# Sum and layer norm ahead of attention: from blocks of four sequences to one sequence at a time in a ring

## What was changed

The sum and the norm are done for one sequence at a time, in a ring of four places (`xr`); the norm is written back in place, TensorE transposes from the ring and the residual is read from it, so GpSimd's copy is gone. Sequences 0 and 1 are settled ahead of the loop; within it sequence n+2 is settled while n is in its slots: sum and statistics on VectorE in slot 1, mean and variance in slot 3, the reciprocal root on GpSimd in slot 4 (an add and a power of -0.5 in place of ScalarE's square root and VectorE's reciprocal), the shift on VectorE in slot 7, the norm on ScalarE in slot 8. There is one loop of four rounds on ScalarE and VectorE in place of two of two; at its end it settles sequences that are not there, for which the accumulators get three spare sequences of zeros. The norm behind attention takes its root on GpSimd too.

```diff
+SPARE_SEQS = 3
...
+                for n in range(SPARE_SEQS):
+                    rows = k.d_acc[c][P + TOK + n * T:P + TOK + (n + 1) * T]
+                    sp.dma_start(rows.rearrange("(p r) h -> p (r h)", r=2), zeros[:, 0:2 * H]).then_inc(filled, 16)
...
-    COPY_AT = 4
-    NORM_AT, SQRT_AT, OUT_AT = 8, 11, 12
+    NORM_AT, OUT_AT = 8, 12
+    SUM_AT, MEAN_AT, ROOT_AT, SHIFT_AT, SETTLE_AT, LOAD_AHEAD = 1, 3, 4, 7, 8, 3
+    NORM_ROOT_AT = 9
...
-        settled, added = (there(1, F32, 2 * AU, H) for _ in range(2))
+        xr, added = there(1, F32, AU, 2 * H), there(1, F32, 2, 2 * H)
...
# SyncE
+            def load(n, slot):
+                for c, out in enumerate((xr[:, slot % AU, :], added[:, slot % 2, :])):
+                    sp.dma_start(out.rearrange("p (t h) -> p t h", h=H),
+                                 k.d_acc[c][bass.ds(n * T + P, T)].rearrange("(t p) h -> p t h", p=P))\
+                        .then_inc(pre_loaded[slot % 2], 16)
+            load(0, 0)
+            load(1, 1)
             sp.dma_start(k.bias_flat, k.d_bias).then_inc(bias_loaded, 16)
+            wait(sp, pre_vec, 0, "sum")
+            load(2, 2)
+            with sp.Fori(0, SEQS // AU) as i:
+                for s in range(AU):
+                    wait(sp, c_vec, i * AU + s, "res")
+                    wait(sp, pre_vec, i * AU + s + 1, "sum")
+                    load(i * AU + s + LOAD_AHEAD, s + LOAD_AHEAD)
...
# GpSimd
-            def phase_a(n, settled_by=None):
-                wait(pool, a_pen, n - 1, "xT")
-                if settled_by is not None:
-                    wait(pool, pre_sca, settled_by, "out")
-                nc.gpsimd.tensor_copy(xc[:, :], k.x[:, bass.ds(n * (2 * H), 2 * H)]).then_inc(a_pol.sem, 1)
...
+            def root(steps, n, ready, var, out):
+                wait(pool, ready, n, "mv")
+                nc.gpsimd.tensor_tensor(out, var, eps[:, 0:out.shape[-1]], ALU.add).then_inc(steps.sem, 1)
+                wait(pool, steps, n, "var")
+                nc.gpsimd.tensor_tensor(out, out, half[:, 0:out.shape[-1]], ALU.pow).then_inc(steps.sem, 1)
...
-                        if v == COPY_AT:
-                            phase_a(n + 2, i + 1 if s == AU - 2 else None)
+                        if v == ROOT_AT:
+                            settle_root(n + 2)
+                        if s == AU - 1 and v == NORM_ROOT_AT:
+                            norm_root(i)
...
# ScalarE
-            settle_root(0)
-            settle_out(0)
+            settle(0, 0)
             split_hi(0, 0)
             phase_a("x", 0, 0)
+            settle(1, 1)
             for v in range(SLOTS):
                 for step in A_AT.get(v, []):
                     phase_a(step, 1 if step == "x" else 0, 0)
-            settle_root(1)
-            settle_out(1)
-            for i, settle in settle_loops(act):
+            with act.Fori(0, SEQS // AU) as i:
...
+                        if v == SETTLE_AT:
+                            settle(n + 2, (s + 2) % AU)
...
# VectorE
-            SETTLE_AT = {(1, 6): lambda j: settle_sum(j, 0), (1, 8): lambda j: settle_stats(j, 0),
-                         (2, 6): lambda j: settle_sum(j, 1), (2, 8): lambda j: settle_stats(j, 1),
-                         (3, 7): settle_variance, (3, 12): settle_inverse}
...
-            for i, settle in settle_loops(dve):
+            with dve.Fori(0, SEQS // AU) as i:
...
-                        if settle and (s, v) in SETTLE_AT:
-                            SETTLE_AT[s, v](i + FIRST)
+                        if v == SUM_AT:
+                            settle_sum(n + 2, (s + 2) % AU)
+                        if v == MEAN_AT:
+                            settle_mean(n + 2)
+                        if v == SHIFT_AT:
+                            settle_shift(n + 2)
```

More of the change, by code:

```diff
@@ L283, in _ @@
                         sp.dma_start(rows.rearrange("(p r) h -> p (r h)", r=GROUP), zeros).then_inc(filled, 16)
-            sp.wait_ge(filled, 16 * (LOADS_AHEAD + ACCS + GROUPS * (FILLS + 1)))
+            sp.wait_ge(filled, 16 * (LOADS_AHEAD + ACCS * (1 + SPARE_SEQS) + GROUPS * (FILLS + 1)))
         @block.gpsimd
@@ L1512, in attention_stage @@
         negate = k.att_const[:, 0:1]
-        xc = sb("xc", [P, 2 * H])
         xhi = sb("xhi", [P, KT, T], F16)
@@ L1542, in attention_stage @@
         mv = sb("mv", [P, 2 * AU, 2])
-        std = sb("std", [P, 2 * AU])
         rstd = sb("rstd", [P, 2 * AU])
-        settled, added = (there(1, F32, 2 * AU, H) for _ in range(2))
[L1546 to L1550, removed]
+        xr, added = there(1, F32, AU, 2 * H), there(1, F32, 2, 2 * H)
+        pre_st, pre_mv = sb("pre_st", [P, 2, 6]), sb("pre_mv", [P, 2, 2])
+        pre_rstd, pre_shift = (sb("pre_" + n, [P, 2]) for n in ("rstd", "shift"))
+        pre_vec = Steps(sem("settle_vector_steps"), ["sum", "stats", "mv", "shift"])
+        pre_pol = Steps(sem("settle_pool_steps"), ["var", "rstd"])
+        norm_pol = Steps(sem("norm_pool_steps"), ["var", "rstd"])
+        half, eps = (sb(n, [P, 2 * AU]) for n in ("half", "eps"))
+        pre_sca = Steps(sem("settle_scalar_steps"), ["out"])
+        pre_loaded, bias_loaded = [sem(f"settle_loaded{n}") for n in range(2)], sem("bias_loaded")
         nat_names, unit_names = [f"max{u}" for u in range(NN)], [f"unit{v}" for v in range(NU)]
@@ L1554, in attention_stage @@
         a_pen = Steps(sem("a_tensor_steps"), ["xT", "kv", "q0", "q1"] + nat_names + ["maxT"])
-        a_pol = Steps(sem("a_pool_steps"), ["copy"])
         scores = Steps(sem("b_scores"), unit_names)
@@ L1565, in attention_stage @@
         c_pen = Steps(sem("c_tensor_steps"), ["wo"])
-        norm_vec = Steps(sem("norm_vector_steps"), ["mv", "rstd", "out"])
-        norm_sca = Steps(sem("norm_scalar_steps"), ["std"])
+        norm_vec = Steps(sem("norm_vector_steps"), ["mv", "out"])
         ready, passed = sem("constants_ready"), k.vector_waits
@@ L1584, in wait @@
             eng.wait_ge(steps.sem, steps.after(n, name))
[L1586 to L1593, removed]
         @block.sync
         def _(sp):
[L1597 to L1603, removed]
-            sp.dma_start(k.bias_flat, k.d_bias).then_inc(bias_loaded, 16)
-            with sp.Fori(1, SEQS // AU) as j:
-                load(j)
+            def load(n, slot):
[5 more added lines that the diff above has]
+            load(1, 1)
+            sp.dma_start(k.bias_flat, k.d_bias).then_inc(bias_loaded, 16)
+            wait(sp, pre_vec, 0, "sum")
[5 more added lines that the diff above has]
+                    load(i * AU + s + LOAD_AHEAD, s + LOAD_AHEAD)
+            for n in range(2):
+                sp.wait_ge(pre_loaded[n], 16 * (SEQS + LOAD_AHEAD + 1 - 2 * n))
         @block.gpsimd
         def _(pool):
-            for s in (a_pol, probs, c_pol):
+            nc.gpsimd.memset(half[:, :], -0.5)
+            nc.gpsimd.memset(eps[:, :], LN_EPS)
+            for s in (probs, c_pol, pre_pol, norm_pol):
                 s.start(pool)
@@ L1634, in split_lo, with settle_root, norm_root @@
                     .then_inc(c_pol.sem, 1)
-            phase_a(0, 0)
+            def root(steps, n, ready, var, out):
[3 more added lines that the diff above has]
+                nc.gpsimd.tensor_tensor(out, out, half[:, 0:out.shape[-1]], ALU.pow).then_inc(steps.sem, 1)
+            def settle_root(n):
+                wait(pool, pre_sca, n - 1, "out")
+                root(pre_pol, n, pre_vec, pre_mv[:, :, 1], pre_rstd[:, :])
+            def norm_root(i):
+                wait(pool, norm_vec, i - 1, "out")
+                root(norm_pol, i, norm_vec, mv[:, :, 1], rstd[:, :])
+            settle_root(0)
+            settle_root(1)
             split_lo(0, 0)
-            phase_a(1)
             pool.wait_ge(bias_loaded, 16)
@@ L1656, in _ @@
             split_lo(SEQS, 1)
+            norm_root(SEQS // AU)
         @block.tensor
@@ L1662, in _, with phase_a @@
             pe.wait_ge(ready, 2)
-            def phase_a(step, n, par):
+            def phase_a(step, n, par, slot_of):
                 q, kh = q_[:, par], kh_[:, par]
                 if step == "x":
-                    wait(pe, a_pol, n, "copy")
+                    wait(pe, pre_sca, n, "out")
                     wait(pe, a_sca, n - 1, "shift")
@@ L1671, in phase_a @@
                             last = nc.tensor.transpose(ps[:, 0, m * T + t * P:m * T + (t + 1) * P],
-                                                       xc[:, t * H + m * P:t * H + (m + 1) * P], k.ident[:, :])
+                                                       xr[:, slot_of, t * H + m * P:t * H + (m + 1) * P], k.ident[:, :])
                     last.then_inc(a_pen.sem, 1)
@@ L1735, in project @@
                 last.then_inc(c_pen.sem, 1)
-            phase_a("x", 0, 0)
+            phase_a("x", 0, 0, 0)
             for v in range(SLOTS):
                 for step in A_AT.get(v, []):
-                    phase_a(step, 1 if step == "x" else 0, 0)
```

(63 more changed lines are left out.)

## What the kernel has to compute

```python
x = _layernorm(x + _L0_ffn_ref(x, ...), axis=-1)      # mixture of experts: its result lies in two accumulators in HBM
x = _layernorm(x + _L1_attn_ref(x, Wq, Wk, Wv, Wo), axis=-1)
x = _layernorm(x + _L1_ffn_ref(x, W1, W2, W3), axis=-1)

def _layernorm(x, axis=-1, eps=1e-05):
    m = jnp.mean(x, axis=axis, keepdims=True)
    v = jnp.var(x, axis=axis, keepdims=True)
    return (x - m) / jnp.sqrt(v + eps)

def _L1_attn_ref(x, Wq, Wk, Wv, Wo):                  # 16 heads of 16, 4 groups of keys and values
    scores = jnp.einsum('bqgrd,bkgd->bgrqk', q, k) * scale + bias
    attn = jax.nn.softmax(scores, axis=-1)
    o = jnp.einsum('bgrqk,bkgd->bqgrd', attn, v).reshape(B, S, Hd)
    return o @ Wo.T
```

## Baseline

| what | value |
|---|---|
| median of 3 runs | 1783.16 us (1780.18 to 1783.25) |
| the profiled execution | 1785.59 us, span 1783.8 us, granted clock 0.912 |
| busy share of the span | PE 80%, DVE 62%, ACT 43%, POOL 48% |
| attention stage, from its first load to its last output | about 998 to 1507 us of the span |
| first exponential of the loop's four rounds | at 1053.02, 1167.71, 1280.52, 1389.84 us |
| from the last exponential of a round to the first of the next | 12.4, 12.4 and 11.0 us |
| one table load of ScalarE in this stage | 1.28 us |

### One profiled run, no edit

The page is one execution under the profiler, slowest core; times in us unless marked ns, Lnnn a source line. Parts: engine busy times, 40 slices in busy tenths (PEclk is TensorE's granted clock), DMA queues, the critical chain, the costliest instruction groups (busy, mean ns, idle before and its releaser), DMA issues. The chain is left out here.

```text
span 1783.8 us, 36815 instructions
## 1 busy us (share of the span) xinstructions
PE 1425.9 (80%) x10449; PEld 927.5 (52%) x10451; DVE 1112.1 (62%) x2613; ACT 775.9 (43%) x1562; POOL 847.5 (48%) x742
## 2 busy tenths in 40 slices
PE   3667572449999888998989168888899896999997
PEld 1333231427777666666666145555565563566564
DVE  3888985575565455565656367767666665454554
ACT  2656652324444344444444235454544442343443
POOL 2455462425556366666766327757567664000000
PEclk9878786569999999999999589989899997999999
DMA  6344543003223366666666510010000000000000
GB/s 209 125 134 143 166 127 126 1 17 111 104 104 110 114 115 122 115 122 117 119 113 119 150 55 1 2 48 1 2 1 2 1 1 1 1 24 12 12 24 24
DMA packets 94782, 129.19 MB, mean 72 GB/s; under 512 B 10480, under 2 KB 78320, under 8 KB 94320
## 3 DMA queue, kind: packets, MB, share of 16 engines
q1 hardware_dynamic: 67824, 90.29, 16.4%
q0 software_dynamic: 26880, 37.83, 12.0%
HBM read 55.23 MB, written 72.85 MB: 72 GB/s over the span
## 5 line engine op out<-in xcount | busy, mean ns | idle before, releaser
L1647 POOL TENSOR_TENSOR moe_lo<-moe_lo,moe_hi 128x512 f32<-128x512 f32 x192 | 249.2, 1314 | 170.8 <-ACT moe_lo L1842 169.2
L1323 POOL DMA_INDIRECT acc<-ex_y,ex_token x144 | 223.9, 1555 | 132.3 <-DVE ex_y L1403 72.3
L1842 ACT ACTIVATE moe_lo<-ps 128x512 f32<-128x512 f32 x192 | 114.5, 597 | 163.4 <-PE ps L1758 161.2
L1893 DVE TENSOR_REDUCE at_top<-ps 128x2 f32<-128x512 f32 (+1 forms) x204 | 130.5, 680 | 68.4 <-PE ps L1712 66.3
L1000 POOL DMA_INDIRECT slots<-sh_rows,sh_slot x128 | 124.3, 971 | 96.4 <-DVE sh_slot L1126 64.9
L1348 ACT ACTIVATE ex_sil<-ps 128x176 f32<-128x176 f32 x146 | 46.4, 318 | 211.1 <-PE ps L115 207.2
L1753 PE MATMUL ps<-at_q,moe_hi 128*128 128x512 f16 x384 | 117.7, 389 | 18.1 <-ACT moe_lo L1842 9.1
L113 PE MATMUL ps<-tm_xhi,l_hi 128*128 128x512 f16 x192 | 79.3, 413 | 65.9 <-POOL tm_xlo L299 65.9
L2084 POOL COPY ff_xc<-x 128x1024 f32 x9 | 10.3, 1140 | 219.1 <-PE ps L2097 209.9
L1390 DVE SCALAR_TENSOR_TENSOR ex_hid<-ex_sil,ex_weight,ps 128x176 f32<-128x176 f32 x146 | 58.0, 397 | 89.7 <-ACT ex_sil L1348 89.6
L113 PE MATMUL ps<-ff_xhi,l_hi 128*128 128x512 f16 x256 | 97.9, 382 | 2.4 <-DVE ff_xlo L2178 2.4
(11 more groups left out here) (301 smaller groups left out, 4426.8 us busy)
## 6 DMA issues: line engine op xcount, KB each, us to landing
ex_rows<-slots SPq DMA_DIRECT2D x150, 144.5 KB
slots<-x SPq DMA_DIRECT2D x72, 289.0 KB, 4.2
tm_wraw<-in_moe SPq DMA_DIRECT2D x64, 186.0 KB, 2.4
moe_lo<-acc SPq DMA_DIRECT2D x8, 1024.0 KB, 6.8
acc<-x SPq DMA_DIRECT2D x34, 128.0 KB, 3.6
x<-in_x SPq DMA_DIRECT2D x4, 1024.0 KB, 11.1
acc<-x SPq DMA_DIRECT2D x8, 512.0 KB, 4.9
out<-x SPq DMA_DIRECT2D x8, 512.0 KB, 2.9
```

The lines of the kernel that those rows point to most:

```text
L1323: nc.gpsimd.indirect_dma_start(k.d_acc[s % ACCS], bass.IndirectOffsetOnAxis(token[:, s:s + 1], 0), y[:, s % YRING, :], None, compute_op=AL ...
L1647: nc.gpsimd.tensor_tensor(pr[:, v % RING_P, :], ex[:, v % RING_E, :], bias[:, g, t - kt, :, :].rearrange("p r n -> p (r n)"), ALU.mult)\
L1842: nc.scalar.activation(ex[:, v % RING_E, :], ps[:, 3 + v % 2, :], ACT.Exp, scale=SCALE)\
L1893: nc.vector.tensor_reduce(top[:, t, g, r0:r0 + heads], ps[:, 1 + u % 2, :].rearrange("p (r n) -> p r n", r=heads), AX_X, ALU.max).then_inc ...
```

## On the chip

The edit cost 1.6% of the run time.

| | us |
|---|---|
| before, median | 1782.52 (1780.18 to 1783.25) |
| after, median | 1810.95 (1809.52 to 1814.65) |
| ratio, 95% interval | 1.0165 (1.0147 to 1.0183) |
| profiled span before, after | 1783.8, 1807.7 |

What follows compares the result with a forecast made beforehand. TensorE was taken as nearly always busy in the steady loop, held up by late VectorE or GpSimd; ahead of it the stage waits for block norms. 30 us added, 27 removed gave 1786 us, range 1766 to 1802.

Steps and rivals of the forecast that it cites:

- The start: Ahead of the loop: without the second block's norm, the first exponential comes near 1034 instead of 1053.02; about 19 us gained.
- The sum in slot 1: VectorE's sum and statistics right ahead of the row maxima delay TensorE about 1.4 us in each of 16 sequences; 23 us lost.
- The loop made up none of it at its waits for GpSimd: Strongest counter-case: TensorE's delay is made up at waits for GpSimd, a third of 30 us remains, time near 1767 us.
- The norm in slot 8: ScalarE waits for the shift, then norms 1.1 us; GpSimd's last products up to 0.9 us later, half counted; 7 us lost.
- The back edges: Between rounds of the loop: the table loads and long norms there are removed; some 4 us gained.
- The old blocks inside the first two rounds: In the loop's first two rounds: the old blocks' work is removed; about 4 us gained.
- GpSimd's power in slot 4: In the loop: GpSimd's power should fit into its idle time behind slot 4; nothing added to the sum.

## Review

### Why the prediction was wrong

The forecast was 1786 us, with 1802 as the upper bound; 1810.95 were measured, and slower by 28 us where 3 had been said. The main cause of the measured outcome is where the new work stands in the loop, not how much it is. The changed loop takes 28.32 us a sequence in place of 25.39: 1.65 us because the sum and its statistics stand on VectorE right ahead of the row maxima that free TensorE's banks, and 1.28 us because ScalarE's norm waits for a shift that stands behind the residual's statistics. With the first alone moved, undisturbed sequences took 26.67 us; with the second alone moved, 27.04 us; with both moved, 25.45 us and 1765.55 us as a whole, against 1786.71 for the kernel before on the same chip.

- **The start, 19 us gained: right, a little less.** It was said that one sequence in place of blocks lets the first exponential come near 1034 us; it came at 1032.11 against 1053.02. Of the 20.9 us, 3.7 had been won before the stage began in that execution, so the change gave 17.2.
- **The sum in slot 1, 23 us lost: right in mechanism, a little small.** TensorE was said to lose 1.4 us a sequence at the maxima; it waited 1.75 us where it had waited 0.1 (1.0 us in all over ten sequences). The sum took 0.92 us there beside GpSimd's products, not the 0.68 us of the residual's add that it had been priced by; moved to slot 5, where GpSimd was idle in 14 of the 16 sequences, it took 0.68 in these. The loop made up none of it at its waits for GpSimd, as had been held possible: with the sum moved away a sequence is shorter by the whole 1.65 us. 16 x 1.65 = 26 us.
- **The norm in slot 8, 7 us lost: the step that failed most.** The delay of GpSimd's last products by up to 0.9 us was seen, but only half of it was counted. It is paid in full: the multiplication of the values waits for GpSimd's last product in every sequence, 1.1 us before the change and 1.91 us after. The shift was taken to be done at once behind the residual's statistics and took 0.69 us, and it put VectorE's next maxima back as well (0.28 us more on TensorE). Where the last 0.2 of the 1.28 us a sequence arise is not told apart. In all 16 sequences that is 20 us, not 7; moving shift and norm to slot 5 gave back 24 us.
- **The back edges, 4 us gained: wrong in sign.** The table loads were said to go with the square root. The trace after has one of 1.28 us ahead of the first exponential of each round all the same; only the loads of the square root's table went, and at the back edges VectorE had waited no more than 0.46 us for a square root behind one. And the power of the norm behind attention, 1.64 us of GpSimd ahead of the round's last two products, was not in the sum. The back edges became longer by 1.0, 0.9 and 2.6 us and the stage's end by 2.7; with that root back on ScalarE and VectorE, and its table loads too, the time fell by 7 us (the intervals of the two touch), and in the traces the back edges and the end became 7.6 us shorter.
- **The old blocks inside the first two rounds, 4 us gained: about right.** In those rounds sequences had taken up to 26.8 us, against 25.4 in the last two; from a round's first sequence to its fourth (between their last exponentials) it was 79.3 against 76.2 us.
- **GpSimd's power in slot 4, free: right.** Add and power took 0.19 and 0.70 us at 1440.35 to 1441.3, and GpSimd waited 3.42 us behind the product that followed.

So the sum stood at 30 lost against 27 gained; it should have been some 53 against 23: 26 for the sum, 20 for the norm and 7 at the back edges and the end, against 17 at the start and 6 for the old blocks. That makes about 30 us; 28 were measured.

### What to carry to other kernels

When work is moved into a loop that is paced by waits between engines, price it by place: find on the receiving engine the stretch in which it waits for the pacing engine (here 2.64 us on VectorE in slot 5, 4.4 us on ScalarE before its next exponential), and check that nothing ahead of the pacing engine's next wait stands behind it. A wait that the pacing engine shows in every period has no slack, however short it is: here TensorE's 1.1 us at the values became 1.91 us, and the whole 0.8 us was paid in each sequence. And take the whole chain of one value together, since a consumer in an idle slot still blocks its in-order engine if its input is made behind other work.

### What the runs showed of the hardware that was not expected

- **TensorE's clock fell behind some waits of 1.91 us, and behind none of 1.1 to 1.2 us.** Where the values waited 1.91 us (the changed kernel, and those with the sum alone or the one root alone moved), the granted clock fell right behind it in 11 of 36 sequences inside a round (1, 5 and 5 of 12), to between 0.50 and 0.73 over 3 us, and the sequence took up to 1.6 us more; where they waited 1.1 to 1.2 us (the kernel before, and those with shift and norm moved or both places changed) none of 36 shows it. In each of the sequences with the long wait TensorE had been busy for the same 2.8 us of the 5 us ahead, and the clock fell in some and not in others; what decides it these runs don't tell.
- **A shift of 128x2 on VectorE took from 0.15 to 1.10 us.** It took 0.69 us where GpSimd's product ran beside it, ending as the product ended (1.10 us once, ahead of the loop, with GpSimd busy beside it), and 0.15 us in slot 5, where GpSimd was idle in 14 of the 16 sequences:

```profile
1448.92 1.28 POOL L1660 TENSOR_TENSOR moe_lo<-moe_lo,moe_hi 128x512 f32<-128x512 f32 x1 [0.38 <-ACT moe_lo L1845]
```

```profile
1452.70 0.15 DVE L1946 SCALAR_TENSOR_TENSOR at_pre_shift<-at_pre_mv,at_pre_rstd 128x2 f32<-128x2 f32 x1
```

The first line is GpSimd in the kernel after, beside the shift at 1449.52 shown above: both end at 1450.2. The second is the kernel with shift and norm in slot 5. The Trainium skill, "SBUF — State Buffer", section "SBUF: two separate sides", says that VectorE and GpSimd share a pair of ports under an exclusive lock, and that a VectorE instruction with two inputs in SBUF and a GpSimd instruction that reads SBUF block one another for a whole instruction. The trace agrees: 0.69 us beside a product, 0.15 us without one.
- **A loop's first exponential paid a table load in every round.** In the kernel after, ScalarE runs no square root in the loop, and yet a load of 1.28 us stands ahead of each round's first exponential, as it did before, when a square root ran in each round.
